# An attention and mixture-of-experts layer on one core: a few steps reordered in the batch loop, the last batch and the start of the tile phase

**Profiler page.** One profiled execution on the slowest core, in us unless ns is written; L12 is line 12 of the kernel. 1 busy time (PEld: TensorE's weight loads), 2 busy tenths in 40 slices (PEclk: granted clock), 3 DMA queues, 4 the chain that ended last, 5 costly groups with the idle time before them and its releaser, 6 DMA issues.

```text
span 358.5 us, 10913 instructions
## 1 busy us (share of the span) xinstructions
PE 338.5 (94%) x2835; PEld 282.7 (79%) x2835; DVE 288.3 (80%) x1290; ACT 247.8 (69%) x908; POOL 192.4 (54%) x369
## 2 busy tenths in 40 slices
PE   7999999999999999999999999999999998989993
PEld 6776779777977797779777977797778766989993
DVE  4789986898788878887898789878988886886771
ACT  3786776588757875887588668866886665756662
POOL 7155454366636663666366637553757552245653
PEclk9999999999999999999999999999999999999997
DMA  6999202000300030003000300040002933223420
GB/s 199 249 362 263 94 2 91 4 2 1 123 0 0 0 121 0 0 0 121 0 0 0 121 0 0 0 136 0 0 0 86 403 150 128 58 89 98 126 69 15
DMA packets 21564, 27.88 MB, mean 78 GB/s; under 512 B 3650, under 2 KB 16790, under 8 KB 21537
## 3 DMA queue, kind: packets, MB, share of 16 engines
q1 hardware_dynamic: 19776, 23.85, 21.0%
q0 software_dynamic: 1504, 3.16, 2.4%
q10 hardware_dynamic: 256, 0.56, 0.4%
HBM read 19.00 MB, written 9.01 MB: 78 GB/s over the span
## 4 chain that ended last, share of the span: by engine, by line
PE 49%; DVE 22%; ACT 12%; issue 10%; DMA 4%; DVEq 1%; SPq 1%; POOLq 1%; ACTq 0%; POOL 0%
PE ps_kv L1375 10%; PE ps_o L1375 9%; ACT prob L579 9%; PE ps_w L1375 8%; DVE prob L875 6%; PE ps_s L1375 6%; PE ps_t L1375 5%; PE ps_t L1505 5%; DVE prob_T L921 5%; PE ps_q L1375 4%; DVE row_fix L909 2%; DVE rs_t L826 2%; DMA out<-tile_out,tile_in 2%; DMA w_in<-in_L_xattn_Wv 1%; ACT k_T L563 1%
## 5 line engine op out<-in xcount | busy, mean ns | idle before, releaser
L438 POOL TENSOR_SCALAR prob<-prob,row_inv 128x128 f32<-128x128 f32 (+1 forms) x256 | 106.8, 437 | 120.8 <-DVE row_inv L915 120.6
L579 ACT ACTIVATE prob<-prob,neg_max 128x128 f32<-128x128 f32 (+1 forms) x256 | 113.0, 450 | 25.0 <-DVE neg_max L875 24.8
L921 DVE COPY prob_T<-ps_t 128x384 f32<-128x384 f32 x123 | 63.1, 549 | 14.8 <-PE ps_t L1505 14.5
L875 DVE CUSTOM_DVE_ANT_0 prob<-ps_s,mask_now 128x128 f32<-128x128 f32 x206 | 57.4, 336 | 0.4 <-PE ps_s L1375 0.4
L1505 PE MATMUL ps_t<-ident,prob 128*128 128x128 f32 x384 | 53.9, 276 | 0.6 <-DVE prob_T L921 0.5
L1375 PE MATMUL ps_o<-prob_T,v_nat 128*64 128x256 f32 (+1 forms) x512 | 51.1, 334 | 1.8 <-DVE prob_T L921 1.2
L1505 PEld LDWEIGHTS ps_t<-ident,prob 128*128 128x128 f32 x384 | 43.6, 141 | 11.2 <-issue 8.3
L579 ACT ACTIVATION_READ_ACCUMULATOR prob<-prob,neg_max 128x1 f32 x256 | 50.0, 195 | 0.0
L1375 PEld LDWEIGHTS ps_o<-prob_T,v_nat 128*64 128x64 f32 x512 | 31.6, 136 | 16.3 <-DVE prob_T L921 2.6
L1375 PE MATMUL ps_s<-k_T,q_T 64*128 64x128 f32 (+1 forms) x412 | 41.7, 331 | 1.3 <-DVE neg_max L875 1.3
L1375 PE MATMUL ps_q<-in_T,w_in 128*128 128x256 f32 x118 | 37.4, 398 | 4.8 <-DVE neg_max L875 3.5
(11 more groups left out here) (207 smaller groups left out, 609.7 us busy)
## 6 DMA issues: line engine op xcount, KB each, us to landing
ctx_buf<-in_ctx SPq DMA_DIRECT2D x8, 768.0 KB
sorted_rows<-pad_rows SPq DMA_DIRECT2D x8, 642.5 KB, 4.5
tile_in<-sorted_rows SPq DMA_DIRECT2D x24, 128.5 KB, 2.1
packs<-in_L_ffn_W SPq DMA_DIRECT2D x1, 2048.0 KB
packs<-in_L_ffn_W SPq DMA_DIRECT2D x8, 256.0 KB
nat<-in_ctx SPq DMA_DIRECT2D x8, 128.0 KB, 3.5
nat<-in_x SPq DMA_DIRECT2D x1, 768.0 KB, 6.4
w_in<-in_L_xattn_Wk SPq DMA_DIRECT2D x2, 256.0 KB, 4.5
```

The source lines that it names most:

```text
L438: g.tensor_scalar(prob[:, slot, lo:hi], prob[:, slot, lo:hi], row_inv[:, slot, t:t + 1], 1.0, ALU.mult, ALU.mult).then_inc(prob_ready, 1)
L579: s.activation(prob[:, slot, lo:hi], prob[:, slot, lo:hi], ACT.Exp, bias=neg_max[:, slot, t:t + 1], scale=-1.0, accum_out=row_sum[:, slot, ...
L875: v.tensor_tensor_reduce(out=prob[:, slot, lo:hi], in0=scores, in1=mask_now[:, lo:hi], scale=-SCALE, scalar=FLOOR, op0=ALU.add, op1=ALU.mi ...
L921: v.tensor_copy(prob_T[:, slot % TSLOTS, :], ps_t[slot % 2][:, 0:W3]).then_inc(probT_kept, 1)
```

**Old kernel.**

| what | value |
| --- | --- |
| time, median of 3 | 360.23 us (359.61 to 360.56) |
| the profiled execution | 360.26 us, span 358.5 us |
| TensorE busy | 338.5 us, 94% of the span |
| VectorE, ScalarE, GpSimd busy | 288.3, 247.8, 192.4 us |
| TensorE busy, 203 to 243 us (loop) | 39.08 of 40 us |
| TensorE busy, 302.5 to 318 us (first tiles) | 14.43 of 15.5 us |
| TensorE busy, 318 to 336 us | 16.39 of 18 us |
| TensorE busy, 336 to 351.6 us | 15.60 of 15.6 us |
| scatter of one half batch, issue to landing, 160 to 172 us | 3.3 us |

**Task.**

```python
x  = x + tanh(g_xattn) * attention(layernorm(x), ctx, ctx, mask)   # B=8, S=256, D=128, 16 heads of 64, causal
h  = layernorm(x)
e  = argmax(softmax(h @ Wr + br))                # router: one of E=8 experts per token
for i in range(8):                               # experts: 128 -> 512 -> 128, ReLU
    xi  = h * (e == i)                           # a token of another expert goes in as zeros
    out = out + relu(xi @ W1[i] + b1[i]) @ W2[i] + b2[i]
x  = x + tanh(g_ffn) * out
```

**Patch.** In the loop, the transposes of the next batch's inputs (`input_transposes`) are issued before the values products of the first step and no longer after the scores; steps 0 and 1 of the norm (`second_norm`) come before the second pair of copies, steps 5 and 6 come in step `g=0`, and step 3 of the choice in `g=2`. In the last batch, router, ranks, scatter and the table of tiles come sooner; eight filler matmul passes (`FILL`) are gone, and the transposes of the last pair follow the values product of the pair before. In the tile phase, transposes are put ahead of or inside products, stores 2 and later wait for an earlier event, and VectorE's order changes. The diff is cut to its core.

```diff
                         sum_context(b + 1)
-                    if last and j == 4:
+                    if last and j == 3:
                         pool.wait_ge(padded, 16 * (E + 1))
                         scatter(b - 1, [0])
-                    if last and j == 5:
+                    if last and j == 4:
                         scatter(b - 1, [1])
 ...
                 if tile == SOON + 1:
+                    pool.wait_ge(h_done, EARLY)
+                elif tile == SOON + 2:
                     pool.wait_ge(tileT_done, EARLY + 1)
-                elif tile > SOON + 1:
-                    pool.wait_ge(h_done, tile + EARLY - SOON - 1)
+                elif tile > SOON + 2:
+                    pool.wait_ge(h_done, tile + EARLY - SOON - 2)
                 store(tile, tile)
 ...
                         keep_x2T(b - 1)
-                    if last and 8 * b + j + 1 >= SHARED and j < PAIRS - 1:
+                    if last and 8 * b + j + 1 >= SHARED and j < PAIRS - 2:
                         keep_probT(8 * b + j + 1, (2 * j + 3) % SLOTS)
 ...
                             exponential(8 * b + j + AHEAD, h, (2 * (j + AHEAD) + h) % SLOTS)
+                            if last and j == PAIRS - AHEAD - 1 and h == 0:
+                                keep_oT(b, 8 * b + j, j, 8 * b + j + 1)
                     if last and j == 1:
 ...
                         keep_y(b)
-                    if last or first and j < 2:
+                    if last and j != PAIRS - AHEAD - 1 or first and j < 2:
                         keep_oT(b, 8 * b + j, j, 8 * b + j + 1)
 ...
                         early_w1(0)
-                    if last and j == 6:
-                        for tile in range(1, 3):
-                            early_w1(tile)
+                    if last and j == PAIRS - 2:
+                        keep_probT(8 * b + j + 1, (2 * j + 3) % SLOTS)
+                        early_w1(1)
                     if first and j == 0:
 ...
+            early_w1(2)
             keep_tileT(0, 0)
 ...
                     if g == 3:
-                        for step in (3, 4, 5):
+                        for step in (4, 5):
                             choose(b - 1, step)
 ...
                             keep_probT(p, h, (2 * j + h) % SLOTS)
+                        second_norm(b - 1, 0)
+                        second_norm(b - 1, 1)
                     for h in range(2):
 ...
                     invert_sums(p + SUMS, 2 * (j + SUMS) % SLOTS)
-                    for step in ((0, 1, 2, 3, 4), (5, 6, 7, 8, 9, 10, 11), (), ())[g]:
+                    for step in ((2, 3, 4, 5, 6), (7, 8, 9, 10, 11), (), ())[g]:
                         second_norm(b - 1, step)
                     if g == 2:
-                        for step in range(3):
+                        for step in range(4):
                             choose(b - 1, step)
 ...
             early_rest(0)
-            early_w2(5)
             dve.wait_ge(x2T_done, B)
 ...
             finish(0, 0)
-            early_rest(1)
             for step in range(6):
                 choose(B - 1, step)
+            early_rest(1)
             finish(1, 1)
+            early_w2(5)
             for step in range(4):
 ...
             finish(2, 2)
-            for step in range(9):
+            for step in range(5):
                 late_table(step)
 ...
             finish(3, 3)
+            for step in range(5, 9):
+                late_table(step)
             early_w2(6)
 ...
                         scores(p + AHEAD, (j + AHEAD) % PAIRS, b + (j + AHEAD) // PAIRS)
-                    if last and j == PAIRS - 2:
-                        for _ in range(FILL):
-                            mm(ps_kv[:, 0:P], ident[:, :], ident[:, :])
                     for h in range(2):
-                        if j < PAIRS - 1:
+                        if j < PAIRS - 1 and not (last and j == PAIRS - 2):
                             transpose_probs(p + 1, h, (2 * j + 2 + h) % SLOTS)
 ...
                     if last:
-                        if j == 3:
-                            ranks(b - 1)
                         if j == 2:
 ...
                             empty_products(0)
+                            router(b - 1)
                             empty_products(1)
 ...
                             last_projection(0)
+                        if j == PAIRS - 2:
+                            for h in range(2):
+                                transpose_probs(p + 1, h, (2 * j + 2 + h) % SLOTS)
                         if j >= 2:
                             last_projection(j - 1)
+                        if j == 2:
+                            ranks(b - 1)
                     elif first and j < 2:
 ...
                         values(p, j, p - 1)
-                    if last and j == 2:
-                        router(b - 1)
                     if first and j == 0:
 ...
                 if last:
-                    last_projection(PAIRS - 1)
                     tile_transpose(0, 0)
+                    last_projection(PAIRS - 1)
+                    tile_transpose(1, 1)
                 else:
 ...
                     project_kv(nb, a + 1)
+                    if g == 0:
+                        input_transposes(b + 1)
                     if g == 3:
 ...
                     two_scores(p + 4, (j + 4) % PAIRS, b + (j + 4) // PAIRS, nb, a + 1)
-                    if g == 0:
-                        input_transposes(b + 1)
                 output_projection(b)
 ...
                     if between and c == FC // 2:
-                        between(B - 1)
+                        between()
                     last = mm(ps_h[r % 2][:, c * P:(c + 1) * P], w1_now[:, r % W1R, c * P:(c + 1) * P],
 ...
-            def second_product(tile, r):
+            def second_product(tile, r, between=None):
                 wait(pe, out_ready, tile - 1)
                 for c in range(FC):
+                    if between and c == FC // 2:
+                        between()
                     pe.wait_ge(h_kept, FC * tile + c + 1)
 ...
+            def norm_of_last():
+                norm_transposes(B - 1, B)
+            def eighth_tile():
+                tile_transpose(EARLY, EARLY % RING)
+            def ninth_tile():
+                tile_transpose(EARLY + 1, (EARLY + 1) % RING)
             first_product(0, 0, True)
-            tile_transpose(1, 1)
             for tile in range(1, EARLY):
-                if tile == LN_AT:
-                    norm_transposes(B - 1, B)
-                first_product(tile, tile, True, ranks if tile == LN_AT + 1 else None)
+                first_product(tile, tile, True)
                 if tile < EARLY - 1:
                     tile_transpose(tile + 1, tile + 1)
+                pe.wait_ge(w2_ready, tile)
+                second_product(tile - 1, tile - 1, norm_of_last if tile == LN_AT else None)
                 if tile == LN_AT:
                     router(B - 1)
-                pe.wait_ge(w2_ready, tile)
-                second_product(tile - 1, tile - 1)
+                if tile == LN_AT + 1:
+                    ranks(B - 1)
             pe.wait_ge(w2_ready, EARLY)
-            second_product(EARLY - 1, EARLY - 1)
-            tile_transpose(EARLY, EARLY % RING)
+            second_product(EARLY - 1, EARLY - 1, eighth_tile)
             for tile in range(EARLY, MT):
-                first_product(tile, tile % RING)
-                tile_transpose(tile + 1, (tile + 1) % RING)
+                first_product(tile, tile % RING, between=ninth_tile if tile == EARLY else None)
                 if tile > EARLY:
+                    tile_transpose(tile + 1, (tile + 1) % RING)
                     pe.wait_ge(w2_ready, tile)
 ...
 LAST_NORM = {0: (0,), 1: (1, 2, 3), 4: (4, 5, 6, 7), 7: (8, 9), 9: (10, 11)}
-LAST_CHOOSE = {17: (0, 1, 2, 3, 4, 5)}
-LAST_PLACE = {21: (0, 1), 22: (2, 3)}
-LAST_TABLE = {28: (0, 1), 30: (2, 3, 4, 5, 6, 7)}
-EARLY_W2 = (34, 38, 39, 40, 41)
+LAST_CHOOSE = {13: (0, 1, 2, 3, 4, 5)}
+LAST_PLACE = {17: (0, 1, 2, 3)}
+LAST_TABLE = {21: (0, 1), 28: (2, 3, 4), 32: (5, 6, 7)}
+EARLY_W2 = (34, 35, 38, 39, 40)
 HALF = H * DK // 2
 ...
 SOON = 1
-FILL = 4
 QUAD = 32
```

More of the change, by code:

```diff
@@ L1686, in batch @@
                 if last:
+                    tile_transpose(0, 0)
                     last_projection(PAIRS - 1)
-                    tile_transpose(0, 0)
+                    tile_transpose(1, 1)
                 else:
```

**Effect.** Run time went down by 1.6%.

| | before | after |
| --- | --- | --- |
| time, median of 8 | 360.26 us | 354.26 us |
| ratio, 95% interval | | 0.9835 (0.9817 to 0.9852) |
| profiled execution, its span | 360.26 us, 358.5 us | 353.78 us, 351.9 us |

The change made the kernel 6.0 us faster.

What follows compares the result with a forecast made beforehand. TensorE was taken to bound the kernel nearly everywhere the change acts. From 360.2 us, 2.3 (loop), 1.4 (last batch) and 1.6 (tile phase) gave 354.9, set to 355.3 us for partly moved waits, between 352.8 and 358.4.

Steps and rivals of the forecast that it cites:

- the loop's term: Six loop turns: fewer norm steps before maxima and earlier input transposes save 2.3 us, a third to half of 5.8 us waits.
- TensorE bounds the loop, and its idle time is the gain: Nearly everywhere the change acts: TensorE is busy 94% of the span; gain comes only from idle time and eight filler passes.
- the scores would end later against the maxima of the second step: Loop, second step: waits partly move, as its scores now end later against the maxima; no separate size given.
- The last batch, 1.4 us: Last batch: 1.06 us of filler goes, and a 0.36 us wait of the transposes behind it; 1.4 us taken.
- The tile phase, 1.6 us: Tile phase: some four waits of 0.37 us for a copied transpose go, plus a little from sooner stores; 1.6 us.
- The way to the other side: Loop: norm step 0 waits for the previous scatter, 6 us lost against 5 gained, about 361.5 us; chance of slower 0.06.

**Why the prediction was right, and where its sum was wrong.**

The forecast was 355.3 us, in a range of 352.8 to 358.4; the kernel takes 354.26 us, against 360.26 us. The main cause is VectorE's order inside the loop of batches 1 to 6: with the loop changes alone the kernel took 353.99 us against 359.85 us before, and with all other changes alone 360.27 us. Within the loop, putting two norm steps back ahead of the third step's maxima cost 4.5 us, and putting one step of the expert choice back cost 1.4 us; putting TensorE's input transposes back cost nothing (353.82 us). What the two earliest norm steps give by themselves was not tested. That the total came out 1.0 us from the forecast is luck: the loop's term was 4.1 us too small, and the two others were 1.6 and 1.8 us too large.

- **TensorE bounds the loop, and its idle time is the gain.** Right. A turn fell from 35.56 to 34.50 us with its matmuls unchanged, and six turns make the 6.4 us.
- **The loop term, 2.3 us.** This is the step that was mis-sized: it measured 6.4 us. The prediction took the 5.8 us of listed waits as the ceiling and a third to a half of it as the gain. Both were too low. Of the listed waits 4.4 us went (5.8 us became 1.4 us), three quarters and not a half. And a listed wait is too low as a measure of what its end brings, since the ends of matmuls in the profile are modelled. From the small product ahead of the third step's projection to that projection, 0.89 us became 0.24 us where 0.51 us was listed as idle; and across the fourth step's values products, 1.86 us became 1.45 us where 0.20 us was listed. Those two places, 0.65 and 0.41 us, are the whole gain of that turn (35.52 us became 34.50 us). Start-to-start times of the same matmuls would have shown them; the idle column did not.
- **What the loop's terms are made of.** The prediction saw the norm ahead of the maxima. It did not see that `choice_b`, the last step of the expert choice and an operation of 0.17 us on VectorE, took 0.64 us in each turn of the kernel before, because it started while GpSimd's last residual add ran and ended as that add ended. One step moved from the fourth to the third part of the turn brought it ahead of the add; with that step put back `choice_b` took 0.63 us again and, in the profile, the six turns took 2.4 us longer. The page "SBUF — State Buffer" of the Trainium skill, section "SBUF: two separate sides", calls the port pair that VectorE and GpSimd share an exclusive lock, taken by a VectorE operation with two SBUF inputs against a GpSimd operation that reads SBUF; by that rule the loser waits for the other's end, and the traces agree within 0.04 us.
- **That the scores would end later against the maxima of the second step.** Right: 0.22 us for the copied inputs became 0.24 us for the maxima, and with the input transposes put back it became 0.22 us again, with the same time.
- **The last batch, 1.4 us for the eight filler passes and the wait behind them.** It measured -0.2 us (33.85 us before, 34.03 us after). The filler ended at 297.42 us, and the copy that the transposes behind it waited for ended at 297.63 us, so it stood in time in which TensorE would have waited anyway. Waits of 0.54, 0.42 and 0.97 us came in, in place of 0.60, 0.36 and 0.23 us. The expert choice of batch 6, four places sooner in VectorE's schedule, now runs beside GpSimd's residual operations:

```profile
277.90 0.80 DVE L977 TENSOR_TENSOR hit<-logits,best 128x16 f32<-128x16 f32 x1
278.73 0.54 DVE L981 TENSOR_TENSOR hit<-hit,e_less 128x16 f32<-128x16 f32 x1
...
279.50 0.63 DVE L988 TENSOR_TENSOR choice_b<-e_less,pick 128x16 bf16<-128x16 f32 x1
```

  The same three took 0.17, 0.18 and 0.18 us in the kernel before; each now ends 0.03 to 0.04 us after one of GpSimd's operations (278.67, 279.23, 280.10 us). Later two copies of expert weights, with 1.26 and 0.34 us of idle time ahead of them on VectorE, stand ahead of the last pair's `prob_T`, where the kernel before had one. That these hold the last batch is argued from the trace; no run put them back alone.
- **The tile phase, 1.6 us for four waits of 0.37 us and sooner stores.** The waits of 0.37 us did go, as said, but the phase measured -0.2 us (48.50 and 48.70 us). The gain was given back by VectorE, whose chain from the router's input to tile 4's result took 11.1 us where it had taken 10.1 us, with one weights copy and the table of the late tiles placed otherwise; TensorE waited 1.69 us for it, and 0.39 us one product sooner, and then ran at a granted clock of 0.50. With VectorE's order of before in this phase alone, these waits were 0.43 and 0.79 us, the clock stayed at 1.00, the phase took 46.7 us, 1.8 us less than in the kernel before, close to the 1.6 us forecast, and the kernel 352.65 us.
- **The way to the other side, that the norm's first step waits for the scatter and TensorE pays it.** The wait is real, but TensorE did not pay. VectorE waited in four places for 1.6 us in all, up to 1.0 us at once, where it waited none before; the turn stayed at 34.50 us. In the kernel before, the copies that follow had come after 1.44 us of idle time, and the early steps took that up. The price named for this way, about 361.5 us, is also 0.3 us off its own terms: 360.2 us with 6 us lost and 5 us gained is 361.2 us.

**What to carry to other kernels.**

Where an in-order engine saturates, size a reordering by start-to-start times between the same two of its instructions in like steps, not by the idle column; then ask which short operation of another engine stands ahead of what it waits for. Look for one operation whose duration differs between occurrences (174 and 630 ns for the same 16 elements): here it pointed to a collision, and starting it 0.2 us sooner against the other engine was worth more than its own length. When waits are cut at several places of a phase, one that grows can take back more than itself, if the idle stretch also brings the clock down.

**What the runs showed of the hardware.**

A VectorE `tensor_tensor` of 128 x 16 elements took 0.17 us alone and 0.62 us behind a GpSimd `tensor_tensor` of 128 x 256, and ended 0.04 us after it; in the last batch of the kernel after, three within 2.3 us were held so, for 1.4 us in all, while a `tensor_reduce` of the same size between them took 0.17 us.

TensorE's granted clock fell from 1.00 to 0.50, its lower level of 1.2 GHz, after a stretch from 308 to 312 us in which it was busy for 2.1 of 4 us. It fell in the kernel after and in the kernel with the loop changes undone, at the same place in the program (there 0.50 from 320 to 322 us), and not in the kernel before, where three stretches of 2 us in a row, 316 to 322 us, had 1.75, 1.48 and 1.63 us busy at a clock of 1.00. The same row of products took 4.10 us with the fall in it and 2.99 us without. The fall may not come in every execution: with the loop changes undone, the three executions with a mean granted clock of 0.997 or 0.998 took 359.0 to 359.3 us, and of the seven with 0.991 to 0.994 six took 360.2 to 361.9 us and one 358.8 us.
